# An attention and feed-forward kernel: keys and values of the first context projected apart, a new order of loads and first stacking transfers, and the last block's end in two halves of 256 tokens

## The chip, the cores and the metric

The kernel runs on one core of one Trainium2 chip. TensorE (PE) multiplies into PSUM, VectorE (DVE), ScalarE (ACT) and GpSimd (POOL) work beside it, and SyncE (SP) mostly issues transfers; ACT and POOL issue some too. The engines go through their own lists of instructions in order and meet at semaphores. The metric is the device time of one execution in microseconds (us); less is better.

## The reference

A cross-attention over a short context, added to x, then a gated feed-forward step with a shift by one token, added again. Cut to what matters:

```python
# B=4 sequences of N=1024 tokens, C=256, context M=154, H=16 heads of D=16
def xattn(x1, x2):                                   # x1 = layernorm(x), x2 = context
    q = layernorm(heads(x1 @ Wq.T), ln_g, ln_b) * SCALE
    k = layernorm(heads(x2 @ Wk.T), ln_g, ln_b)
    v = heads(x2 @ Wv.T)
    return merge(softmax(q @ k.T) @ v) @ Wp.T + bp
def ffn(x):                                          # x_prev: x one token earlier, 0 for the first
    xr = mu_r * x + (1 - mu_r) * x_prev
    xk = mu_k * x + (1 - mu_k) * x_prev
    return sigmoid(xr @ W_r) * (square(relu(xk @ W_k)) @ W_v)
x = x + xattn(layernorm(x), context)
x = x + ffn(layernorm(x))
```

## The kernel before, in words

**Tiling.** The 4096 tokens are taken in 8 blocks (`BLOCKS`) of 512 tokens (`T`), two blocks to a sequence and so to a context. A block has four tiles of 128 tokens (`J`); the 256 features are two chunks of 128 (`KC`), and the 16 heads are four groups (`GROUPS`). Everything is written out by hand: each engine has one function with its list, and `rounds` runs `one_round(t, ...)` for the eight blocks. A round attends block t, `prepare`s block t + 1 (its norm, queries, and with an odd block the next context's keys), and `finish`es block t − 1 (projection, second norm, feed-forward). The last round has nothing to prepare.

**Start.** Before the rounds stands a prologue. SP loads x (`load_x`), `aux` (mu, the head norm's weights, `bp` and an identity matrix for transposes), and the context `cx` (`load_context`); ACT issues the weights, keys and values first in one transfer (`wkv_in`), then `WQ`, then the rest. DVE takes the mean of each head out of the weights of keys and of queries (`centred`), the queries being done second. PE then projects keys and values of the first context together, 8 products of 512 columns into the two banks of `ps_w` (`keys`, L352), transposes the normalized x (L305), projects the queries (L312), and once DVE has worked out the heads' norms and placed the values (`place_values`, L912 and L914, into `vm` and `vr`), transposes queries and keys. Queries are held as a high and a low part (`qh`, `ql`), which SP and POOL copy into the stacked tile `xq`, 12 transfers of 32 rows: high, high again, low, for four pairs r of heads each (`stack_queries`, L249; the second high copy is POOL's for block 0, L1248). The first group of heads needs r = 0 and 1. Then come the scores for the maxima (`score_units`, L392, with DVE's L967), their transposes (L399), and the rounds.

**Attention in a round.** For each group: exact scores (`attend`, L413 and L417), exponentials (ACT, L684), weighting of values (`weigh_values`, L425 and L428), a copy of the sums to SBUF (L688), their transposes (`values_transposed`, L436), and a division (`divide`, L983 and L985, into `on`).

**End of a block.** `on` is transposed (`o_transposed`, L305), split in high and low parts (ACT L693, DVE L993), and projected by `project_parts`: three fp32r products in place of one in f32, 12 for each half of the tokens (L321 to L323). DVE adds the residual (L1000) and takes the row statistics (L866, L870), POOL the reciprocal deviation (`rstd`, L1167 to L1170), ACT and DVE normalize (L598, L1149); PE transposes (L305), ACT copies (L700) and scales the shifted copy (L708), DVE mixes (L1008). PE makes keys (L465) and gate (L312); ACT squares and makes a tanh (L726), turns it into a gate (L737), splits the squares (L732, with DVE's L1155, or POOL's L1201 in rounds); PE multiplies by the values' weights, again in parts (L321 to L323); DVE, or POOL in rounds (L1208), joins all (L1018, L1159). For the last block nothing else is left to do beside this chain, and it stands after the last round, all 512 tokens at a time but for the projections, which go by halves of the tokens into two banks of `ps_w`.

## Time and profile before

| | before |
|---|---|
| time, median of 3 runs | 506.6 us (503.33 to 506.81) |
| time of the profiled execution | 503.34 us |
| its span, first to last instruction | 501.5 us |
| PE busy (matmul) | 418.4 us (83%) |
| DVE busy | 327.9 us (65%) |
| ACT busy | 285.6 us (57%) |
| POOL busy | 121.2 us (24%) |
| mean granted clock of PE | 0.93 |

The span leaves out 1.84 us of the profiled execution's own time. Busy shares are averages over a start, eight rounds and an end, which have different limits; the chain of waits, followed back from the last instruction, says at each place what the time hangs on.

### The profile page before, as it was taken

The numbers are of one execution on the slowest core, as the hardware profiler recorded it, in microseconds if no ns is written. First come the engines' busy times: TensorE is split into PE (matmuls) and PEld (weight loads), VectorE is DVE, ScalarE is ACT, GpSimd is POOL, SyncE is SP. The second block draws the span as 40 slices with busy tenths as digits, with TensorE's granted clock in tenths as the row PEclk, the third lists the DMA queues.
The fourth block names the chain that finished last, engine by engine and source line by source line (L and its number), as shares of the span: only waits on it lengthen the run. The fifth ranks groups of instructions, "written<-read, shape, count | busy, mean of one in ns | idle before, by whom it ended". The sixth has DMA issues, their size and how long they took to land.

```text
span 501.5 us, 6404 instructions
## 1 busy us (share of the span) xinstructions
PE 418.4 (83%) x2096; PEld 266.2 (53%) x2096; DVE 327.9 (65%) x916; ACT 285.6 (57%) x547; POOL 121.2 (24%) x153
## 2 busy tenths in 40 slices
PE   3445888997889999997999899997999899899556
PEld 1333543465375756574566656563667456545434
DVE  5763376459975785479965866589966856642423
ACT  2533354428584687457574776376674966466143
POOL 4033301004532303216421304118231132102200
PEclk9865799799899999999999999998999999889959
DMA  6141005000501141112301150114102141000101
GB/s 226 40 99 28 16 31 128 14 20 26 126 3 44 45 95 35 56 45 45 84 1 45 44 128 3 54 44 103 27 3 85 25 105 44 1 3 1 44 0 42
DMA packets 16516, 25.18 MB, mean 50 GB/s; under 512 B 2244, under 2 KB 8772, under 8 KB 16484
## 3 DMA queue, kind: packets, MB, share of 16 engines
q1 hardware_dynamic: 14436, 18.75, 15.4%
q0 software_dynamic: 1232, 4.20, 2.6%
q10 hardware_dynamic: 816, 1.84, 1.0%
q8 instruction: 17, 0.28, 0.2%
q14 instruction: 15, 0.12, 0.1%
HBM read 7.40 MB, written 4.19 MB: 23 GB/s over the span
## 4 chain that ended last, share of the span: by engine, by line
PE 60%; ACT 15%; DVE 15%; DMA 4%; issue 3%; SPq 2%; POOL 0%; DVEq 0%; POOLq 0%; ACTq 0%
PE ps_w L312 8%; PE ps_b L392 7%; PE ps_w L465 7%; PE ps_o L428 5%; PE ps_o L425 5%; ACT e L684 5%; PE ps_a L413 4%; PE ps_w L305 3%; PE ps_w L352 3%; PE ps_w L321 3%; PE ps_w L323 3%; PE ps_w L322 3%; DVE nmax L967 3%; PE ps_a L417 2%; SPq L249 2%
## 5 line engine op out<-in xcount | busy, mean ns | idle before, releaser
L967 DVE TENSOR_REDUCE nmax<-ps_b 128x2 f32<-128x308 f32 x256 | 110.2, 471 | 49.9 <-PE ps_b L392 46.2
L392 PE MATMUL ps_b<-kb,xq 98*128 98x308 f32 x256 | 86.5, 399 | 15.5 <-DVE nmax L967 7.9
L684 ACT ACTIVATE e<-ps_a 128x512 f32<-128x512 f32 x160 | 84.8, 612 | 10.4 <-PE ps_a L413 5.3
L392 PEld LDWEIGHTS ps_b<-kb,xq 98*128 98x128 f32 x256 | 48.5, 202 | 56.9 <-DVE nmax L967 33.7
L413 PE MATMUL ps_a<-xq,kb 102*128 102x512 f32 x128 | 47.6, 453 | 14.0 <-ACT e L684 9.4
L688 ACT ACTIVATE osb<-ps_o 128x512 f32<-128x512 f32 x32 | 19.1, 597 | 52.8 <-PE ps_o L428 52.8
L465 PE MATMUL ps_w<-xk,w 128*128 128x512 f32 x64 | 37.8, 725 | 6.2 <-DVE ql L902 3.2
L1201 POOL TENSOR_TENSOR qh<-xd,ot 128x1024 fp32r<-128x1024 f32 x7 | 16.5, 2355 | 97.7 <-ACT ot L732 79.1
L1167 POOL TENSOR_TENSOR nm<-mv,minus_one 128x4 f32<-128x4 f32 x17 | 3.3, 196 | 151.5 <-DVE mv L870 151.5
L983 DVE RECIPROCAL rl<-ps_o 128x16 f32<-128x16 f32 x32 | 8.2, 255 | 47.4 <-PE ps_o L436 47.3
L413 PEld LDWEIGHTS ps_a<-xq,kb 102*128 102x128 f32 x128 | 23.0, 193 | 28.7 <-ACT e L684 19.5
L425 PE MATMUL ps_o<-e,vr 128*128 128x512 f32 x64 | 36.4, 651 | 0.9 <-ACT e L684 0.9
L677 ACT ACTIVATE ct<-ps_b 8x512 f32<-8x512 f32 x32 | 18.8, 587 | 31.5 <-PE ps_b L399 31.5
L428 PE MATMUL ps_o<-e,vm 128*32 128x512 f32 x256 | 36.2, 640 | 0.0
L312 PE MATMUL ps_w<-w,xr 128*128 128x256 f32 x128 | 30.2, 380 | 0.0
L1208 POOL TENSOR_TENSOR rt<-rt,x 128x512 f32<-128x512 f32 x14 | 17.9, 1278 | 50.1 <-DVE rt L1018 50.1
L312 PE MATMUL ps_w<-w,x1t 128*128 128x256 f32 x112 | 27.2, 385 | 0.1
L312 PEld LDWEIGHTS ps_w<-w,xr 128*128 128x128 f32 x128 | 23.2, 190 | 3.4 <-issue 0.7
L465 PEld LDWEIGHTS ps_w<-xk,w 128*128 128x128 f32 x64 | 13.7, 227 | 18.9 <-issue 14.5
L312 PEld LDWEIGHTS ps_w<-w,x1t 128*128 128x128 f32 x112 | 20.6, 189 | 4.7 <-ACT x1t L613 1.9
L352 PE MATMUL ps_w<-w,cx 128*128 128x512 f32 x32 | 16.2, 652 | 8.2 <-DMA cx<-context 8.2
L714 ACT ACTIVATE xd<-ps_w 128x512 f32<-128x512 f32 x16 | 9.7, 603 | 22.6 <-PE ps_w L465 22.6
(167 smaller groups left out, 875.9 us busy)
## 6 DMA issues: line engine op xcount, KB each, us to landing
xq<-qh SPq DMA_DIRECT2D x60, 128.0 KB, 2.4
x_in<-x SPq DMA_DIRECT2D x9, 512.0 KB, 3.5
xq<-ql SPq DMA_DIRECT2D x32, 128.0 KB, 2.4
out<-rt POOLq DMA_DIRECT2D x7, 512.0 KB, 3.4
w<-weights ACTq DMA_DIRECT2D x1, 1024.0 KB, 6.8
xq<-ct SPq DMA_DIRECT2D x64, 8.0 KB
cx<-context SPq DMA_DIRECT2D x4, 154.0 KB, 2.7
w<-weights ACTq DMA_DIRECT2D x1, 512.0 KB, 5.2
```

What stands on the lines that cost most here:

```text
L312: last = pe.matmul(home[:, hf, C * (j % 2):C * (j % 2) + C], src[:, kc, P * j:P * j + P], w[:, kc, weight, :], start=(kc == 0), stop=(kc = ...
L352: last = pe.matmul(ps_w[:, ch, :], cx[:, kc, P * ch:P * ch + P], w[:, kc, WK:WV + 1, :].rearrange("p a b -> p (a b)"), start=(kc == 0), st ...
L392: pe.matmul(ps_b[:, u % 2, 0:2 * M].rearrange("p (a m) -> p a m", a=2), xq[0:ROW_MAX, par, g, P * j:P * j + P], kb[0:ROW_MAX, t // 2 % 2, ...
L413: done = pe.matmul(ps_a[:, n % 3, :], kb[0:ROWS, t // 2 % 2, h // 2, h % 2, 0:M0], xq[0:ROWS, par, h // 2, :], start=True, stop=True)
L425: pe.matmul(ps_o[:, :], vr[:, t // 2 % 2, gr, :], e[:, (5 * gr + 4) % 10, :], start=True, stop=False, skip_group_check=True)
L428: last = pe.matmul(ps_o[SLOT * k:SLOT * k + SLOT, :], vm[:, t // 2 % 2, 4 * gr + k, :], e[:, (5 * gr + k) % 10, :], start=False, stop=True ...
L465: last = pe.matmul(ps_w[:, hf, :], w[:, kc, FK, P * hf:P * hf + P], xk[:, kc, :], start=(kc == 0), stop=(kc == KC - 1))
L677: nc.scalar.activation(ct[:, :], ps_b[0:8, 0, :], ACT.Copy).then_inc(ct_copied, 1)
L684: nc.scalar.activation(e[:, n % 10, :], ps_a[:, n % 3, :], ACT.Exp).then_inc(e_ready, 1)
L688: nc.scalar.activation(osb[:, :], ps_o[:, :], ACT.Copy).then_inc(o_copied, 1)
L967: dve.tensor_reduce(nmax[:, u // 2, 2 * (u % 2):2 * (u % 2) + 2], ps_b[:, u % 2, 0:2 * M].rearrange("p (a m) -> p a m", a=2), AX_X, ALU.ma ...
L1208: pool.tensor_tensor(rt[:, half], rt[:, half], x2[:, half], ALU.add).then_inc(out_ready, 1)
```

## The change

**Start.** The weights of keys, queries and values come in three transfers, in that order. On SP the context is now ahead of `aux`, which comes in three pieces: identity, then mu and norm weights, and after the second x the part with `bp`. `first_keys` projects the keys alone (8 products of 256 columns); `first_values` does the values into `ps_o` behind the keys' transposes, and DVE places them behind the next block's statistics. SP's first eight stacking transfers go by pairs of heads: high and low of r = 0, 1, then of r = 2, 3. POOL's four stay.

SP's list at the start, before (`x_in`, `aux_sb` and `cx` are the loads, `xq<-osb` rows of ones, `xq<-qh` and `xq<-ql` the stacking transfers):

```order
L235 DMA x_in<-x 128x4x256
L272 DMA aux_sb<-aux 128x420
L239 DMA cx<-context 128x2x154 [waits zeroed]
L277 DMA xq<-osb 2x8x512 [waits ones_made]
L277 DMA xq<-osb 2x8x512
L235 DMA x_in<-x 128x4x256 [waits cx_in]
L249 DMA xq<-qh 32x2x512 [waits qh_ready]
L249 DMA xq<-qh 32x2x512 x3
L249 DMA xq<-ql 32x2x512 [waits ql_ready]
L249 DMA xq<-ql 32x2x512 x3
```

And the stacking transfers of the changed kernel, behind its loads:

```order
L305 DMA aux_sb<-aux 128x256
L272 DMA xq<-qh 32x2x512 [waits qh_ready]
L272 DMA xq<-qh 32x2x512
L272 DMA xq<-ql 32x2x512 [waits ql_ready]
L272 DMA xq<-ql 32x2x512
L272 DMA xq<-qh 32x2x512 x2
L272 DMA xq<-ql 32x2x512 [waits ql_ready]
L272 DMA xq<-ql 32x2x512
```

The first pair's last transfer is the fourth of SP's eight where it was the sixth.

PE's list from the last keys' transposes (`ksr`) to the first maxima (L392 before, L436 now), before:

```order
L370 MATMUL ps_a<-aux_sb,ksr 102x128 [waits kt_copied,ks_ready]
L370 MATMUL ps_a<-aux_sb,ksr 102x128 x3
L392 MATMUL ps_b<-kb,xq 128x308 [waits kt_copied,ones_placed,stacked01_pool,stacked01]
L392 MATMUL ps_b<-kb,xq 128x308
L392 MATMUL ps_b<-kb,xq 128x308 [waits b_read] x6
```

and in the changed kernel:

```order
L414 MATMUL ps_a<-aux_sb,ksr 102x128 [waits kt_copied,ks_ready]
L414 MATMUL ps_a<-aux_sb,ksr 102x128 x3
L398 MATMUL ps_o<-w,cx 128x256 [waits kt_copied,wv_in]
L398 MATMUL ps_o<-w,cx 128x256 x3
L436 MATMUL ps_b<-kb,xq 128x308 [waits kt_copied,ones_placed,stacked01_pool,stacked01]
L436 MATMUL ps_b<-kb,xq 128x308
L436 MATMUL ps_b<-kb,xq 128x308 [waits b_read] x6
```

The eight products of the values stand between the last transposes and the first scores (two chunks of four; a row that ends in x3 stands for one half of a loop where the rest has merged into the row before it).

**End.** In the last round, PE transposes the first two groups' `on` (`end_o_transposed(0)`) ahead of the previous block's second gate product, ACT copies it, and PE does its half of the projection (`end_out_projection(0, .)`) between two scores; the previous block's `ffn_values(1)` moves ahead of the last `values_transposed`. After the round everything goes by halves of 256 tokens, the last block's projection and values are plain f32 products (no split, no high and low), and the tanh is turned into a gate in DVE's two joining instructions. ACT's list after its last `osb` copy, in the changed kernel:

```order
L857 ACTIVATE x1t<-ps_a 128x256 [waits end_ot_ready]
L857 ACTIVATE x1t<-ps_a 128x256
L863 ACTIVATE xn<-x2,nb,rs 128x256 [waits rs2_ready] x2
L868 ACTIVATE x2t<-ps_a 128x2x256 [waits end_xt_ready]
L877 ACTIVATE xk<-x2t,rest 128x256 [waits end_xt_copied]
L877 ACTIVATE xk<-x2t,rest 128x256
L877 ACTIVATE xr<-x2t,rest 128x256 [waits end_xt_copied]
L877 ACTIVATE xr<-x2t,rest 128x256
```

The first half's copy L868 stands behind both halves' norms L863, as it did behind both norms before; then the same list of copy and scalings comes for the second half, and after it square, tanh, square, tanh by halves, where one copy of 1024 columns (L732) and one gate of 1024 columns (L737) are gone.

The diff, cut:

```diff
+
+            def stack_first_queries():
+
+                sp.wait_ge(qh_ready, KC)
+                for pairs in range(2):
+                    for row, src in ((ROW_HI, qh[:, :, :].bitcast(F32)), (ROW_LO, ql)):
+                        if src is ql:
+                            sp.wait_ge(ql_ready, KC)
+                        for r in (2 * pairs, 2 * pairs + 1):
+                            sp.dma_start(xq[row:row + 32, 0, r:G:4, :].bitcast(F32),
+                                         src[32 * r:32 * r + 32, :, :]).then_inc(stacked[pairs], 16)
...
             load_x(0, 0)
-            sp.dma_start(aux_sb[:, :], aux).then_inc(aux_in, 16)
             sp.wait_ge(zeroed, 1)
             load_context(0)
+            sp.dma_start(aux_sb[:, AUX_ID:AUX], aux[:, AUX_ID:AUX]).then_inc(aux_in, 16)
+            sp.dma_start(aux_sb[:, 0:AUX_BP], aux[:, 0:AUX_BP]).then_inc(aux_in, 16)
...
-            stack_queries(0, 0)
+            sp.dma_start(aux_sb[:, AUX_BP:AUX_ID], aux[:, AUX_BP:AUX_ID]).then_inc(bp_in, 16)
+            stack_first_queries()
...
             def q_transposed(t):
+                if t == 0:
+                    pe.wait_ge(kf_copied, 1)
                 for hf in range(2):
...
+            def first_keys():
+                pe.wait_ge(cx_in, 16)
+                for ch in range(2):
+                    for kc in range(KC):
+                        last = pe.matmul(ps_w[:, ch, 0:C], cx[:, kc, P * ch:P * ch + P], w[:, kc, WK, :],
+                                         start=(kc == 0), stop=(kc == KC - 1))
+                    last.then_inc(kp_ready, 1)
+
+            def first_values():
+                pe.wait_ge(wv_in, 16)
+                pe.wait_ge(kt_copied, 4)
+                for ch in range(2):
+                    for kc in range(KC):
+                        last = pe.matmul(ps_o[:, C * ch:C * ch + C], cx[:, kc, P * ch:P * ch + P], w[:, kc, WV, :],
+                                         start=(kc == 0), stop=(kc == KC - 1))
+                last.then_inc(v0_ready, 1)
...
+            def end_o_transposed(hf):
+
+                pe.wait_ge(on_ready, GROUPS * LAST + 2 * hf + 2)
+                home = ps_a[:, 0, :] if hf else ps_b[:, 1, :]
+                for j in range(J):
+                    last = pe.transpose(home[:, P * j:P * j + P], on[:, j, P * hf:P * hf + P], ident)
+                last.then_inc(end_ot_ready, 1)
+
+            def end_out_projection(kc, half):
+
+                for j in (2 * half, 2 * half + 1):
+                    last = pe.matmul(ps_b[:, half, C * (j % 2):C * (j % 2) + C], x1t[:, kc, P * j:P * j + P],
+                                     w[:, kc, WP, :], start=(kc == 0 and j == 2 * half), stop=(kc == 1),
+                                     skip_group_check=True)
+                if kc == 1:
+                    last.then_inc(y_ready, 1)
...
+            def end_gate(half):
+                pe.wait_ge(end_xr_ready, half + 1)
+                end_rows(xr, FR, END_GATE[half], half, end_r_ready)
+
+            def end_values(half):
+                pe.wait_ge(end_kact_ready, half + 1)
+                end_rows(xd, FV, END_VALUES[half], half, end_kv_ready)
...
+                if not prepare:
+                    pe.wait_ge(ct_copied, GROUPS * (t + 1))
+                    end_o_transposed(0)
                 if finish:
                     ffn_gate(t - 1, 1)
...
                 attend(t, par, 15, 18)
+                if not prepare:
+                    pe.wait_ge(end_ot_copied, 1)
+                    end_out_projection(0, 0)
+                    end_out_projection(0, 1)
...
+                if finish and not prepare:
+                    ffn_values(t - 1, 1)
                 values_transposed(t, 3)
-                if finish:
+                if finish and prepare:
                     ffn_values(t - 1, 1)
 
             pe.wait_ge(centred, 1)
...
-            keys(0)
-            pe.wait_ge(aux_in, 16)
+            first_keys()
+            pe.wait_ge(aux_in, 32)
             pe.wait_ge(xn1_ready, 1)
             for hf in range(2):
                 transpose_tiles(xn, hf, x1t_ready, home=ps_a)
@@ -570,23 +674,27 @@
             for hf in range(2):
                 project_rows(x1t, WQ, hf, q_ready, home=ps_b)
             q_transposed(0)
...
             keys_transposed(0, 0, 4)
+            first_values()
             score_units(0, 0, 0, 0, 0, UNITS - 1)
             maxima_transposed(0)
             rounds(one_round)
-            last = BLOCKS - 1
-            o_transposed(last)
-            for hf in range(2):
-                free(hf)
-                out_projection(last, hf)
-            pe.wait_ge(xn2_half_ready, 1)
-            x2_transposed(last)
-            for hf in range(2):
-                ffn_keys(last, hf)
-            for hf in range(2):
-                ffn_gate(last, hf)
-            for hf in range(2):
-                ffn_values(last, hf)
+            end_o_transposed(1)
+            for half in range(2):
+                pe.wait_ge(end_ot_copied, 2 + half)
+                end_out_projection(1, half)
+            end_x2_transposed(0)
+            end_x2_transposed(1)
+            end_keys(0)
+            pe.wait_ge(gated, 2 * LAST + 2)
+            end_gate(0)
+            end_keys(1)
+            pe.wait_ge(x2_ready, 2 * (LAST + 1))
+            end_values(0)
+            end_gate(1)
+            end_values(1)
 
 
...
+                    if b == 0:
+                        act.wait_ge(zeroed, ZEROED)
...
+            def end_ot_first():
+                act.wait_ge(end_ot_ready, 1)
+                nc.scalar.activation(x1t[:, 0, :], ps_b[:, 1, :], ACT.Copy).then_inc(end_ot_copied, 1)
+
+            def end_ot_second():
+                act.wait_ge(end_ot_ready, 2)
+                for half in range(2):
+                    rows_ = slice(HT * half, HT * half + HT)
+                    nc.scalar.activation(x1t[:, 1, rows_], ps_a[:, 0, rows_], ACT.Copy).then_inc(end_ot_copied, 1)
...
+            def end_norm2(half):
+
+                act.wait_ge(rs2_ready, LAST + half + 1)
+                j = 2 * half
...
+            def end_scale(half, mixed, begun):
+                first = KC if mixed is xr else 0
+                act.wait_ge(end_xt_copied, half + 1)
+                rows_ = slice(HT * half, HT * half + HT)
+                for hf in range(KC):
+                    nc.scalar.activation(mixed[:, hf, rows_], x2t[:, 1, hf, rows_], ACT.Copy,
+                                         scale=rest[:, first + hf:first + hf + 1]).then_inc(begun, 1)
...
+            def end_squares(half):
+
+                act.wait_ge(end_k_ready, half + 1)
+                squares = xd[:, :, HT * half:HT * half + HT]
+                nc.scalar.activation(squares, END_KEYS[half].rearrange("p (a m) -> p a m", a=KC),
+                                     ACT.Relu).then_inc(end_relu_ready, 1)
+                act.wait_ge(end_relu_ready, half + 1)
+                nc.scalar.activation(squares, squares, ACT.Square).then_inc(end_kact_ready, 1)
...
+                if not prepare:
+                    end_ot_first()
...
-            act.dma_start(w[:, :, WK:WV + 1, :], weights[:, :, WK:WV + 1, :]).then_inc(wkv_in, 16)
-            act.dma_start(w[:, :, WQ, :], weights[:, :, WQ, :]).then_inc(wq_in, 16)
+            for weight, landed in ((WK, wk_in), (WQ, wq_in), (WV, wv_in)):
+                act.dma_start(w[:, :, weight, :], weights[:, :, weight, :]).then_inc(landed, 16)
...
+            end_ot_second()
+            end_norm2(0)
+            end_norm2(1)
+            end_x2_copy(0)
+            end_scale(0, xk, end_xk_begun)
+            end_scale(0, xr, end_xr_begun)
+            end_x2_copy(1)
+            end_scale(1, xk, end_xk_begun)
+            end_scale(1, xr, end_xr_begun)
+            end_squares(0)
+            end_tanh(0)
+            end_squares(1)
+            end_tanh(1)
...
+            def end_output(half):
+
+                dve.wait_ge(end_gate_ready, half + 1)
+                dve.wait_ge(end_kv_ready, half + 1)
+                dve.scalar_tensor_tensor(half_of(rt, half), half_of(rt, half), 1.0, END_VALUES[half],
+                                         ALU.add, ALU.mult).then_inc(end_gated, 1)
+                dve.wait_ge(end_gated, half + 1)
+                dve.scalar_tensor_tensor(half_of(rt, half), half_of(rt, half), 0.5, half_of(x2, half),
...
+                if b == 0:
+                    dve.wait_ge(v0_ready, 1)
+                    main, other = ps_o[:, 0:C], ps_o[0:M1, C:2 * C]
+                else:
+                    dve.wait_ge(kf_copied, b + 1)
+                    main, other = ps_w[:, 0, C:2 * C], ps_w[0:M1, 1, C:2 * C]
...
             scale_first_keys()
-            dve.wait_ge(zeroed, ZEROED)
-            place_values(0)
...
             norm1_statistics(1, 1, 1)
+            dve.wait_ge(zeroed, ZEROED)
+            place_values(0)
             maxima(0, 0, UNITS - 1)
             split_maxima(0)
             rounds(one_round)
...
+            end_residual(0)
+            end_statistics(0)
+            end_residual(1)
+            end_statistics(1)
+            end_norm2(0)
+            end_norm2(1)
+            end_mix(0, xk, end_xk_begun, end_xk_ready, AUX_MU_K)
+            end_mix(0, xr, end_xr_begun, end_xr_ready, AUX_MU_R)
+            end_mix(1, xk, end_xk_begun, end_xk_ready, AUX_MU_K)
+            end_mix(1, xr, end_xr_begun, end_xr_ready, AUX_MU_R)
+            end_output(0)
+            end_output(1)
...
+            def end_rstd(half):
+                pool.wait_ge(mv2_ready, LAST + half + 1)
+                steps = Steps(pool, p2_steps, 2 * (LAST + half))
+                tiles = slice(2 * half, 2 * half + 2)
+                pool.tensor_tensor(nm[:, 1, tiles], mv[:, 1, tiles, 0], minus_one[:, tiles], ALU.mult)
+                steps.then(pool.tensor_tensor(ve[:, 1, tiles], mv[:, 1, tiles, 1], eps[:, tiles], ALU.add))
+                steps.then(pool.tensor_tensor(rs[:, 1, tiles], ve[:, 1, tiles], minus_half[:, tiles], ALU.pow))
+                pool.tensor_tensor(nb[:, 1, tiles], nm[:, 1, tiles], rs[:, 1, tiles], ALU.mult).then_inc(rs2_ready, 1)
...
-            rstd(1, BLOCKS - 1, mv2_ready, rs2_ready, p2_steps)
+            end_rstd(0)
+            end_rstd(1)
```

## Rows read from the trace of the kernel before

**Rows 1.** The page: the span, and the granted clock in 40 slices.

```profile
span 501.5 us, 6404 instructions
PEclk9865799799899999999999999998999999889959
```

**Rows 2.** Windows: length, busy us of each engine (instructions), granted clock, DMA share, GB/s.

```profile
0.00:56.00 56.00, 28.45 (x94) 17.36 (x94) 30.96 (x105) 21.18 (x52) 19.47 (x44) 0.73 0.30 88
227.00:284.00 57.00, 50.60 (x270) 32.84 (x268) 45.49 (x125) 36.32 (x71) 21.60 (x19) 0.97 0.19 48
455.00:502.00 47.00, 29.96 (x151) 21.31 (x149) 14.73 (x30) 18.05 (x29) 7.25 (x8) 0.83 0.07 23
```

**Rows 3.** Chain of waits, start of the kernel: start us, us, what.

```profile
1.78 6.28 DMA cx<-context
8.19 5.40 PE ps_w L352 x8
...
21.82 0.33 DVE vm L912
...
30.71 0.65 SPq L249
...
35.38 3.88 DMA xq<-ql
...
40.50 0.64 PE ps_b L392
```

**Rows 4.** Timeline, start: start, us, engine, line, what, count, idle before.

```profile
6.78 0.76 DVE L1106 SCALAR_TENSOR_TENSOR w<-wsum,w 128x256 f32<-128x256 f32 x2
15.82 3.69 PE L312 MATMUL ps_b<-w,x1t 128*128 128x256 f32 x16 [1.37 <-ACT x1t L613]
22.99 1.28 DVE L885 TENSOR_REDUCE qst<-ql 128x32 f32<-128x512 f32 x2
39.97 0.86 DVE L967 TENSOR_REDUCE nmax<-ps_b 128x2 f32<-128x308 f32 x2 [5.30 <-PE ps_b L392]
```

**Rows 5.** Windows, PE alone: length, busy (instructions), granted clock, DMA share, GB/s.

```profile
28.00:32.00 4.00, 3.89 (x19) 0.50 0.00 0
32.00:33.00 1.00, 1.00 (x8) 0.94 1.04 205
35.50:55.50 20.00, 12.59 (x30) 0.50 0.20 42
489.00:490.00 1.00, 1.00 (x3) 0.74 0.00 0
```

**Rows 6.** Chain of waits, end of the kernel.

```profile
464.33 0.60 ACT osb L688
...
464.98 0.66 PE ps_o L436 x4
...
483.58 6.62 PE ps_w L465 x8
490.20 3.47 PE ps_w L312 x16
```

**Rows 7.** Timeline, end.

```profile
465.96 0.42 DVE L985 TENSOR_TENSOR on<-ps_o,rl 128x256 f32<-128x256 f32 x1
...
466.85 0.60 PE L305 MATMUL ps_w<-aux_sb,on 128*128 128x128 f32 x4
...
467.88 1.27 POOL L1208 TENSOR_TENSOR rt<-rt,x 128x512 f32<-128x512 f32 x1 [3.15 <-DVE rt L1018]
...
473.76 1.40 DVE L866 BATCH_NORM_STATS2 st<-x 128x6 f32<-128x256 f32 x4
...
475.67 0.19 POOL L1167 TENSOR_TENSOR nm<-mv,minus_one 128x4 f32<-128x4 f32 x1 [5.43 <-DVE mv L870]
...
477.42 1.09 ACT L598 ACTIVATE xn<-x,nb,rs 128x256 f32<-128x256 f32 x2 [8.27 <-POOL nb L1170]
...
481.27 1.33 ACT L708 ACTIVATE xk<-x2t,rest 128x512 f32<-128x512 f32 x2
...
498.26 0.69 DVE L1159 TENSOR_TENSOR rt<-rt,x 128x512 f32<-128x512 f32 x1
```

132 lines of the change are left out of this document (90 added, 42 removed).

## The prediction

> **What bounds the kernel now.** I read the page first, for the span and the granted clock, then windows over the whole span, then the chain of waits at both ends, and the timeline beside it for what the chain passes by. The page gives 501.5 us and a clock that is full or nearly so in the middle and lower at the two ends [rows 1]. The windows say why the ends matter: in a stretch of 57 us in the middle PE has 50.6 us of work, in the first 56 us 28.5, and in the last 47 us 30.0 [rows 2]. In the middle PE is the bound, in the order in which its list stands, and nothing of that order changes before the last round. So what the start gains should reach the end whole: the rounds follow from data and not from a time of day. At both ends the kernel is one long chain that goes from engine to engine, and there every step counts.
>
> At the start the chain waits for the context until 8.06, multiplies for 5.40 us by two weights at once, goes through DVE (values placed from 21.82 on), and from 30.71 to 39.26 through SP's issues and the landing of a stacking transfer, behind which the first maximum starts at 39.97 [rows 3, 4]. At the end it goes from the last sums' copy at 464.33 over projection, norm, keys (483.58), gate and values to 498.95, and the last store closes the span 2.55 us later [rows 6, 7].
>
> **The start, step by step.** The keys' products need the context and the centred weights. DVE has the latter at 6.78 + 0.76 = 7.54 [rows 4], and its own list ahead of that is unchanged. The context lands at 8.06 behind `aux`, which now comes after it; I let it come early enough and PE start at 7.6: gain 0.6. Bounds: nothing, if other transfers take the place of `aux`; not more than 0.65, since DVE is next.
>
> The products: 8 of 512 columns took 5.40. At the clock of 0.50 such a product takes 6.62 / 8 = 0.83, so one of 256 columns 0.42 [rows 6]; the first rows of the kernel have that pace too. Eight take 3.4, with the last one's latency 3.6: keys end at 11.2 for 13.59. With the 0.6 that is 2.4 us for everything that hangs on the keys: the copies, DVE's chain of norms, the key scaling.
>
> DVE's five copies of values stood on that chain from 21.82 to 22.99 [rows 3, 4] and now come later: 1.2 more. The query norms (L885) start at 22.99 − 3.6 = 19.4. Are the queries there? PE's 16 products took 3.69 [rows 4] and start behind the keys' end, the transposes and two copies, at about 13.5; with the two copies by ACT they are ready at about 18.3. Slack 1.1, if the clock is full by then. So `qh` is complete at 30.71 − 3.6 = 27.1.
>
> Stacking: no transfer's data moves before 32.0 (DMA share 0.00 up to there), 1.3 us after SP's first issue, and all twelve have passed by 39.3: 7.3 us for 12, 0.61 each [rows 3, 5]. SP's first pair was sixth of eight in its queue, and landed with the rest. Now four of SP's and, beside them, POOL's four go first: 8 × 0.61 = 4.9 behind 27.1 + 1.3, so 33.3, for 39.26 − 3.6 = 35.7. Gain 2.4. Bounds: 0 if all twelve still have to pass, 3.6 if only the six that the first scores wait for do. I take the middle one, as POOL's four are issued side by side with SP's. The DMA page (the Trainium skill, "DMA: Bandwidth & Descriptors", section "Queues, rings and completion order") says that an engine takes turns between the queues that have work, packet by packet; by that rule POOL's four share with SP's first four and eight must pass, 33.3, while without sharing the six would be through at 32.1. The chain's landing at 39.26 with twelve in flight agrees.
>
> What is late next: the values' eight products now stand ahead of the first scores. They wait for the fourth copy of keys, at about 30.0. At full clock they take 8 × 0.22 = 1.7 (3.47 / 16, [rows 6]), at half 3.4. Then DVE places them, 1.2, ahead of its first maximum: 33.0 or 34.6. The other way, scores from 33.3 make the first maximum possible at 34.0. PE had the full clock from about 32.05, 4 us after it had begun the transposes at 28.1 [rows 5]; shifted by 3.6 that is 28.5, ahead of the values. So the transfers still decide, first maximum at 34.0, gain 6.0; with the half clock 5.4. I take 5.8.
>
> The TensorE page (the Trainium skill, "TensorE: Matmul & The Clock Gate", Part 4, on PE-mode transpose) says that transposes do not count as PE being busy for the clock. By it the values would run at 1.2 GHz and the start gain 5.4. The trace speaks against it: in 28 to 32 PE did nothing but transposes, at 0.50, and in 32 to 33 the clock is 0.94.
>
> **The end, step by step.** Added in the last round, where PE's work stands in a line: four transposes, 0.60, and four products of 256 columns, 0.87. All behind moves by 1.5; the last sums are weighted at 465.8 for 464.3 [rows 6, 7]. From there, in the new order:
>
> - the previous block's twelve products of `ffn_values(1)`, 1.4 (they stood behind the transposes), while ACT copies the sums: 467.1. Transposes 0.66 and division 0.75 (to 466.38 from 465.64 [rows 6, 7]): 468.55.
> - four transposes, 469.25. A copy of 256 columns: between half of 0.60 and all of it, 0.4. Two products of the second chunk, 0.9 with issue and latency: 470.55. DVE must also wait for POOL's last addition, since `x2` is written over: DVE's product for it (L1018) comes behind the division, to 469.3, and POOL takes 1.27 [rows 7]: 470.6, just the same.
> - residual 0.7, two statistics 0.7, two aggregates 0.3: first half 472.4, second 474.1. From POOL's start to the norm's start is 477.42 − 475.67 = 1.75 [rows 7]; the operations are small, so a half costs as much, and POOL does one after the other: 474.2 and 476.0.
> - ACT's copy of the first half's transposes stands behind its norm of the second half: 476.0 + 0.6 = 476.6, copy to 477.2. Two scalings of 256 columns: 1.33 / 2 = 0.67 was one of 512 [rows 7], so 0.33 to 0.67, I take 0.4. Then DVE's mix, 0.4 as L1106's pair has it [rows 4]: first keys at 478.6 for 483.58. Gain 5.0. The halves of the norm buy nothing; the gain is the projection done before and the missing splits.
> - PE then has six pieces of four products of 256 columns (keys, gate, keys, values, gate, values): 1.7 each at half clock, 0.87 at full. Before, keys, gate and the values' 24 products in parts took from 483.58 to 497.5. The clock is half at the start of this, as PE hardly works from 471 on; it rose about 5.9 us after 483.58 (0.74 in 489 to 490 [rows 5]) and 4 us after 28.1. I take 5: three pieces at half, three at full: 478.6 + 5.1 + 2.6 = 486.3. Bounds: 484.9 and 488.9. ACT beside it: copy, eight scalings and the first square end at about 482.1, ahead of the first values at 483.7; the second square at 485.2, in time.
> - DVE joins each half in two passes of 0.69: 487.8, and 2.55 to the end: 490.4.
>
> So the end gains 501.5 − 490.4 = 11.1.
>
> **Sum.** Span 501.5 − 5.8 − 11.1 = 484.6; with the 1.84 around it 486.4, against 503.34 for that execution. Two of the three runs lie 3.3 higher. I don't know what separates them, so I put half of it on: 488.0.
>
> **Rivals.**
> - *The first round runs at full clock.* The stretch 35.5 to 55.5 was all at 0.50 with 12.59 us of PE work [rows 5]: PE had nothing between the transposes' end and the landing. Now the values fill that gap. For it: the gap is only 1.5 us. Against: scores and maxima alternate, PE 0.64 and DVE 0.5 to a pair [rows 3, 4], and much of that is waiting. At most half of 12.6 falls away; half of that, 3 to 4 us: 484.
> - *The clock is half longer at both ends.* Queries at half clock would take 3.7 more, of which 1.1 is slack; values in the start 0.6; the end's six pieces all at half, 2.5 more: 488.0 + 5.7, about 493.5. For it: with keys of half the length PE begins the queries after less work, and a short wait comes between. Against: it rose after 4 us of work at 28.1.
> - *The start's transfers give nothing.* The context lands no sooner and twelve transfers pass as before: 0.6 + 2.4 lost, 491.
> - *No faster.* The clock falls once more in every middle round. In the middle window 0.97 stands for one short fall of that kind [rows 2]; four products of 512 columns at half instead of full cost 1.7 more (0.83 for 0.43 each). To eat 16.9 takes ten such falls in seven rounds. Nothing in the middle is moved against itself, so this has little for it: 503 or more.
> - *The change does not do what it says*: the last block's halves wait for each other so that ACT, not PE, sets the end, each piece behind eight scalings and two copies. I counted ACT's list above with 1.6 us to spare; doubled costs of its 256-column pieces (0.67 for 0.4) would add 2.2 before the first square and about 1 in all: 489, within the forecast.
>
> **How the numbers follow.** The forecast with both ends as priced: 0.63, with its own range 485 to 491. Full clock in the first round, 484: 0.13. Half clock longer, 493.5: 0.12. Start's transfers give nothing, 491: 0.09. No faster: 0.03. Range 483 to 493, which leaves out the last, half of the half-clock case and the far side of the full-clock case. A measurement of this kernel can tell about 1%, 5 us, from no change. All cases but the last lie below 501.5; I give 0.02 to several of the losses coming together. Faster 0.95, same 0.03, slower 0.02.
>
> **What would show each step.** In the changed kernel: first keys' products at 7.6 and their end at 11.2; DVE's L885 counterpart at 19.4; SP's first stacking issue at 27.1; first maximum at 34.0; rounds in the middle with the same distances as before; last sums' copy 1.5 later against its round's start; first keys of the end 12.8 us behind that copy's start (478.6 − 465.8); the last DVE instruction 9.2 behind the first keys. It would be wrong if the context or `wv_in` landed late, if DVE's placing of values held up the maxima by more than 0.6, or if the end's clock did not rise within 6 us.

## The result and the profile after

| | before | after |
|---|---|---|
| time, median (lowest to highest) | 504.98 us (503.33 to 506.81) | 492.96 us (492.75 to 495.60) |
| executions | 4 | 4 |
| ratio to the kernel before, 95% interval | | 0.9756 (0.9715 to 0.9796) |
| the profiled execution's own time | 503.34 us | 492.85 us |
| its span | 501.5 us | 491.0 us |

The changed kernel is 12.0 us faster by the medians and 10.5 by the two profiled executions. The forecast was 488.0 with a range of 483 to 493. The time lies in the range by 0.04 us, and 5.0 above the number; against the sum for the profiled execution (486.4) it is 6.4 more. In the experiments below, an execution more than 1.5% above the fastest of its kernel counts as slow, and the ratios leave it out. The page, the counterpart of [rows 1], shows the clock lower at the start, again in the seventh and eighth slice, and near the end:

```profile
span 491.0 us, 6413 instructions
PEclk9875896899999999999999999999999999999979
```

The windows over start, middle and end (the columns of [rows 2]):

```profile
0.00:56.00 56.00, 31.98 (x124) 21.43 (x125) 32.69 (x112) 23.27 (x56) 19.60 (x44) 0.79 0.30 88
212.00:269.00 57.00, 48.73 (x277) 32.66 (x275) 45.76 (x124) 35.41 (x68) 19.29 (x18) 1.00 0.19 48
440.00:491.00 51.00, 39.49 (x178) 27.77 (x178) 19.21 (x46) 24.95 (x46) 8.26 (x12) 0.93 0.07 22
```

**The start.** The chain of waits after, with the places of [rows 3] (the keys' products, DVE's first query norm, SP's first stacking issue, the landing that released the scores, the first maximum):

```profile
7.61 3.58 PE ps_w L389 x8
...
19.41 1.20 DVE qst L1088 x2
...
27.05 0.66 SPq L272
...
29.21 4.87 DMA xq<-ql
...
34.58 0.49 DVE nmax L1174
```

The first maximum stands at 34.58 where [rows 4] has 39.97, a gain of 5.39. Two rows of the timeline show the values placed in time, 1.5 us ahead of it:

```profile
29.81 1.96 PE L398 MATMUL ps_o<-w,cx 128*128 128x256 f32 x8
...
32.22 0.88 DVE L1122 COPY vr<-ps_o 26x64 f32<-26x64 f32 x4
```

**The middle.** SP's loads of x mark the rounds, as each waits for the same buffer in its own round. Before, the third to the ninth stand at 60.87, 110.70, 167.46, 219.56, 276.13, 328.28 and 384.83; after, the first two and the last of these stand so:

```profile
56.01 0.38 SPq L249 DMA_DIRECT2D x_in<-x  x1
108.21 0.39 SPq L249 DMA_DIRECT2D x_in<-x  x1
...
382.59 0.38 SPq L249 DMA_DIRECT2D x_in<-x  x1
```

So the lead over before is 5.39 at the first maximum, 4.86 at the third load, 2.49 at the fourth, and 2.24 at the ninth. Most of the loss, 2.4 us, falls in one round, and windows of PE (columns as in [rows 5]) say where: the granted clock is half in two stretches. Before, that round had one such stretch, at 86.7 to 93.6.

```profile
68.00:73.00 5.00, 4.06 (x18) 0.93 0.40 87
73.00:79.00 6.00, 5.83 (x19) 0.50 0.88 191
79.00:82.00 3.00, 1.34 (x8) 0.99 0.01 4
82.00:89.00 7.00, 6.68 (x18) 0.54 0.01 3
```

The same weighting of values, first in the timeline after and then before, at half and at full clock:

```profile
74.29 2.08 PE L471 MATMUL ps_o<-e,vr 128*128 128x512 f32 x2 [0.17 <-ACT e L794]
76.30 1.94 PE L474 MATMUL ps_o<-e,vm 128*32 128x512 f32 x8
```

```profile
78.57 1.13 PE L425 MATMUL ps_o<-e,vr 128*128 128x512 f32 x2 [0.17 <-ACT e L684]
79.62 1.07 PE L428 MATMUL ps_o<-e,vm 128*32 128x512 f32 x8
```

Later the balance turns: from the ninth load to the last sums' copy (464.33 before, 461.56 after) it is 79.50 us before and 78.97 after, though the last round has gained work; before had a fall of the clock there, 434.9 to 441.7, and after had none. The last sums' copy but one, after and then before, tells the two apart:

```profile
449.60 0.60 ACT L798 ACTIVATE osb<-ps_o 128x512 f32<-128x512 f32 x1 [1.21 <-PE ps_o L474]
```

```profile
454.28 0.60 ACT L688 ACTIVATE osb<-ps_o 128x512 f32<-128x512 f32 x1 [1.21 <-PE ps_o L428]
```

From there to the last copy, at full clock in both, it is 11.96 us after and 10.05 before: the added work costs 1.91. Ahead of it, from the ninth load, it is 67.01 and 69.45: before's fall cost 2.44.

**The end.** The timeline after, from the last sums' copy through the six pieces of PE to the last work of DVE, the counterpart of [rows 6, 7]:

```profile
461.56 0.60 ACT L798 ACTIVATE osb<-ps_o 128x512 f32<-128x512 f32 x1 [1.72 <-PE ps_o L474]
...
469.98 0.60 ACT L863 ACTIVATE xn<-x,nb,rs 128x256 f32<-128x256 f32 x1 [4.31 <-POOL nb L1380]
471.69 0.60 ACT L863 ACTIVATE xn<-x,nb,rs 128x256 f32<-128x256 f32 x1 [1.10 <-POOL nb L1380]
...
474.29 3.78 PE L558 MATMUL ps_o<-xk,w 128*128 128x256 f32 x8 [0.83 <-DVE xk L1066]
477.87 2.18 PE L565 MATMUL ps_a<-w,xr 128*128 128x256 f32 x8
479.88 1.89 PE L558 MATMUL ps_w<-xk,w 128*128 128x256 f32 x8
...
485.06 1.89 PE L565 MATMUL ps_b<-w,xd 128*128 128x256 f32 x8
...
487.78 0.69 DVE L1078 SCALAR_TENSOR_TENSOR rt<-rt,x 128x512 f32<-128x512 f32 x1
```

The keys come 12.73 us behind the copy (12.8 was forecast), the last work of DVE ends at 488.47, 14.18 behind the keys (9.2 forecast), and 2.53 us remain (2.55). The place to look at is the count at the end of the rows: a piece of four products in the code is eight records of PE, not four.

| stretch, profiled executions | before | after | gain |
|---|---|---|---|
| to the first maximum | 39.97 | 34.58 | 5.39 |
| to the ninth load of x | 344.86 | 348.01 | −3.15 |
| to the last sums' copy (1.91 of work added) | 79.50 | 78.97 | 0.53 |
| to the first keys of the end | 19.25 | 12.73 | 6.52 |
| to the end of the last DVE work | 15.37 | 14.18 | 1.19 |
| to the end of the span | 2.55 | 2.53 | 0.02 |

### The profile page after: what moved, and what is told of

The parts are those of the page before. It is cut to its first block, busy times and chain, and to the rows that moved or that the text cites. A ratio compares the mean times of both kernels' runs of the same rounds, so it can differ in the third digit from the quotient of the medians.

```text
span 491.0 us, 6413 instructions
## 1 busy us (share of the span) xinstructions
PE 412.8 (84%) x2096; PEld 267.7 (55%) x2096; DVE 325.8 (66%) x918; ACT 285.1 (58%) x550; POOL 122.4 (25%) x157
## 4 chain that ended last, share of the span: by engine, by line
PE 58%; DVE 19%; ACT 16%; DMA 3%; issue 3%; SPq 0%; POOL 0%; DVEq 0%; POOLq 0%; ACTq 0%
PE ps_w L337 8%; PE ps_b L436 8%; PE ps_o L474 6%; PE ps_o L471 5%; ACT e L794 5%; PE ps_a L457 4%; DVE nmax L1174 3%; PE ps_w L346 3%; PE ps_w L511 3%; PE ps_w L330 3%; PE ps_a L461 3%; PE ps_w L348 3%; PE ps_w L347 3%; DVE xr L1215 2%; PE ps_w L379 2%
## 5 line engine op out<-in xcount | busy, mean ns | idle before, releaser
L436 PE MATMUL ps_b<-kb,xq 98*128 98x308 f32 x256 | 84.0, 390 | 16.8 <-DVE nmax L1174 13.2
L436 PEld LDWEIGHTS ps_b<-kb,xq 98*128 98x128 f32 x256 | 47.7, 199 | 56.6 <-DVE nmax L1174 38.4
L511 PE MATMUL ps_w<-xk,w 128*128 128x512 f32 x56 | 26.6, 597 | 3.2 <-DVE ql L1105 3.2
L337 PE MATMUL ps_w<-w,xr 128*128 128x256 f32 x112 | 26.6, 381 | 0.0
L443 PEld LDWEIGHTS ps_b<-aux_sb,cs 128*8 128x8 f32 x128 | 8.9, 87 | 25.1 <-DVE cs L1184 14.6
L443 PE MATMUL ps_b<-aux_sb,cs 128*8 128x128 f32 x128 | 20.0, 281 | 2.2 <-DVE cs L1184 2.2
L461 PE MATMUL ps_a<-xq,kr 102*128 102x512 f32 x64 | 21.7, 421 | 0.0
L337 PEld LDWEIGHTS ps_w<-w,xr 128*128 128x128 f32 x112 | 20.2, 190 | 2.4
```

What stands on the lines that cost most here:

```text
L337: last = pe.matmul(home[:, hf, C * (j % 2):C * (j % 2) + C], src[:, kc, P * j:P * j + P], w[:, kc, weight, :], start=(kc == 0), stop=(kc = ...
L436: pe.matmul(ps_b[:, u % 2, 0:2 * M].rearrange("p (a m) -> p a m", a=2), xq[0:ROW_MAX, par, g, P * j:P * j + P], kb[0:ROW_MAX, t // 2 % 2, ...
L443: last = pe.transpose(ps_b[0:8, 0, P * j:P * j + P], cs[:, j].rearrange("p g q -> p (g q)"), ident)
L461: done = pe.matmul(ps_a[:, n % 3, :], kr[0:ROWS, t // 2 % 2, g, :], xq[0:ROWS, par, g, :], start=(g == 2 * gr), stop=(g == 2 * gr + 1))
L511: last = pe.matmul(ps_w[:, hf, :], w[:, kc, FK, P * hf:P * hf + P], xk[:, kc, :], start=(kc == 0), stop=(kc == KC - 1))
```

## Experiments

Three groups of runs, each with the kernel before beside it on the same chip. Its medians were 507.34, 503.53 and 503.89 us, so times are compared within a group, or by their ratio to it, and steps by the traces. The changed kernel itself ran beside the third group only. Its ratio was 0.9756 at first and 0.9804 there, 2.4 us apart, so in the first two groups a difference of that size from the changed kernel is read from the traces alone.

### The start alone

The changed kernel with the end of before put back. In PE's list:

```diff
-            end_o_transposed(1)
...
-            end_values(1)
+            last = BLOCKS - 1
+            o_transposed(last)
...
+            for hf in range(2):
+                ffn_values(last, hf)
```

> Only the start of the change: new order of loads, keys and values apart, first stacking by pairs; the end is that of the kernel before. Theory A (the start gives what its own chain shows, and what the middle takes or gives back are falls of PE's clock that change from run to run): first maximum at 34.6 us as in the changed kernel, 5.4 ahead of the kernel before, and a time 3 to 8 us below before, 5.4 in the mean, the difference to 5.4 standing in rounds where the granted clock is 0.50. Rival B (something in the new start is late for the second round, such as a load or a transfer): 2.4 us are lost again between the third and the fourth load of x each time, with the clock at 1.00 there too or with a wait on a transfer, and the gain is 3.

Measured: 494.88, 501.67, 503.17 and 505.94 us. The median of all four is 502.42; the ratio, 0.9819 (0.9731 to 0.9906), is that of the two lower ones. The first maximum stands at 34.50, so the start gives what it gave above. But the four executions of this one program lie 11 us apart. Their spans and mean granted clocks are 493.1 at 0.958, 499.9 at 0.923, 501.4 at 0.920 and 504.1 at 0.920. The last, the longest, is the only one with a trace. In its trace PE's clock falls twice in the second round (72.0 to 78.8 and 82.2 to 92.5), then for 3.4 us each at 126.6, 242.7 and 345.1, for 10.2 at 433.8, and twice more from 471 on. Up to the last round its list is that of the changed kernel, whose trace has two falls in the second round and no other up to 471. What follows: the start's gain is real and whole at the first maximum. How much of it is seen at the end goes with falls of the clock, and the same list of instructions has more of them in one execution than in another. That these falls make the whole of the 11 us is not shown, as the three shorter executions left no trace.

### The end alone

The start of before, the new end. In PE's list (loads and stacking transfers are put back as well):

```diff
-            first_keys()
+            keys(0)
...
             keys_transposed(0, 0, 4)
-            first_values()
             score_units(0, 0, 0, 0, 0, UNITS - 1)
```

> Only the end of the change, on the start of the kernel before. Theory A (each f32 product is two instructions of PE, so a piece of the end is 1.73 us at full clock and not 0.87, and the last round takes 2.3 more and not 1.5): the last sums' copy to the end of the span takes 29.4 us, for 37.2 before, and 5.4 us are gained in all, less or more by 2.5 with the clock in the middle. Rival B (the forecast's prices: 24.6 us behind the copy): 11.1 gained.

Measured: 497.39 us (496.75 to 501.39), ratio 0.9818 (0.9771 to 0.9864). Its loads of x stand at 61.10 to 385.32, within 0.6 us of before's, with falls of the clock at the same places. The last sums' copy is at 466.60, 2.3 later than before; the span ends at 495.8, 29.2 behind it, for 37.2 before. Of the 2.3, 0.5 is there at the ninth load already; between the last two sums' copies it takes 11.96 us for 10.05, as above. So the end is worth 8.0 − 1.9 = 6.1 us here, and 37.2 − 29.5 − 1.9 = 5.8 in the changed kernel, not 11.1. The trace decides for theory A; the time alone would not. By its ratio the kernel is 9.2 us faster (6.9 to 11.6), more than A allowed. The profiled before, from which the 5.4 was reckoned, has 503.34 us, and this group's executions of it have a median of 507.34, so some 4 us of that lie in the executions of before and not in the end.

### The stacking transfers in the old order

```diff
-                for pairs in range(2):
-                    for row, src in ((ROW_HI, qh[:, :, :].bitcast(F32)), (ROW_LO, ql)):
...
-                        for r in (2 * pairs, 2 * pairs + 1):
+                for row, src in ((ROW_HI, qh[:, :, :].bitcast(F32)), (ROW_LO, ql)):
...
+                    for r in range(4):
```

> The changed kernel with the first stacking transfers in the old order (all high parts, then all low parts). By the forecast the first pair then lands 2.4 later, at most 3.6; by the trace of the changed kernel, where it landed at 34.09 instead of 33.3, 1.6 later: 35.7, and the first maximum at 36.2 for 34.58. Rival (the transfers share the engines so that the order does not matter): 34.1 and no loss. In the time 0 to 2.4 slower than the changed kernel, plus or minus the clock's 2.5.

Measured: 495.83 us (493.62 to 497.59), ratio 0.9768 (0.9721 to 0.9815); the time alone tells it from the changed kernel no more than its spread allows. The trace does. The issues start at 27.23, 0.18 later; the landing is at 35.89 instead of 34.09, and the first maximum at 36.38 instead of 34.58:

```profile
27.23 2.72 SPq L271 DMA_DIRECT2D xq<-qh  x4
...
36.38 0.49 DVE nmax L1173
```

The pairs are worth 1.6 to 1.8 us, not the 2.4 of the forecast and not nothing.

### Keys and values together again

The new loads and transfers are kept, the first context's products are one step again.

```diff
-            first_keys()
+            pe.wait_ge(wv_in, 16)
+            keys(0)
...
             scale_first_keys()
+            dve.wait_ge(zeroed, ZEROED)
+            place_values(0)
```

> The changed kernel with the first keys and values projected together again and placed where they were; loads and stacking stay new. If apart is worth what the forecast says: keys end at 13.0 instead of 11.2 (1.8 later), five copies of DVE are back on the chain (1.2), so first stacking issue at 30.0 for 27.05 and the first maximum 2.5 to 3.0 later than 34.58. Rival (the placing behind the statistics only moves the cost ahead of the first maximum): first maximum within 1.5 of 34.58.

Measured: 498.44 us (495.55 to 501.20), ratio 0.984 (0.9795 to 0.9885). The values' weights had landed, so the products begin at 7.71; but they take longer than in the kernel before:

```profile
7.71 6.56 PE L377 MATMUL ps_w<-w,cx 128*128 128x512 f32 x8 [7.71 <-DMA w<-weights]
```

[rows 3] has 5.40 for the same eight. PE had the half pace there for the first 3.5 us and the full one for the rest; here it kept the half pace up to the last record but one, 6.6 us in all. The first stacking issue is at 31.41 for 27.05 and the first maximum at 39.12 for 34.58: projecting the keys apart is worth 4.5 us in this execution, for the 2.5 to 3.0 expected. Of that, 1.2 (6.56 for 5.40) is the clock, which rose at 13.5 us here and at 11.7 in the kernel before; what is left, 3.3, is about what was expected (1.8 of products and 1.2 of copies).

### The end with half of its products

```diff
-                    for kc in range(KC):
+                    for kc in range(1):
```

in the keys and in the gate and values of the end.

> This kernel leaves out half of the computation of the last block's keys, gate and values (one of the two 128-row parts of each sum), so its time is a price and not a version. Theory A (the six pieces of the end were priced too low: each product of float32 is two instructions of PE, so a piece holds eight and takes 1.73 us at full clock and 3.5 at half, and PE's pieces one behind the other set the end): with half of them the first piece takes 1.8 to 1.9 instead of 3.78, the others 0.9 instead of 1.9, and from the first keys to the last work of VectorE it is 8.5 to 9.5 us instead of 14.2; the time falls by 4.5 to 5.5. Theory B (PE is not what sets the end: copies, scalings and squares of ScalarE between the pieces do): first keys to the last work of VectorE stays at 12 or more, and the time falls by at most 2.

Measured: 488.98 us (485.56 to 491.72), ratio 0.9702 (0.9634 to 0.9771). The first keys stand at 472.04 and DVE's last work at 480.45; its end is 9.1 behind the keys, for 14.18. That is 5.1 less, and what theory A gave. The pieces, the first two and the last:

```profile
472.04 2.07 PE L558 MATMUL ps_o<-xk,w 128*128 128x256 f32 x4 [0.83 <-DVE xk L1066]
473.90 1.91 PE L565 MATMUL ps_a<-w,xr 128*128 128x256 f32 x4
...
478.60 1.03 PE L565 MATMUL ps_b<-w,xd 128*128 128x256 f32 x4
```

With four records instead of eight, a piece has the length that the forecast gave it (from start to start 1.86 and 1.71 at half clock, 0.87 and 0.86 at full, for 1.7 and 0.87), and so has the stretch. ScalarE does not hold PE back even so. By the ratios the time fell by only 2.7 us (0.9702 for 0.9756), less than the 4.5 to 5.5 expected, or by 5.1 against the 0.9804 of the third group; the trace settles it.

### ScalarE's first half ahead of its second norm

```diff
             end_norm2(0)
-            end_norm2(1)
             end_x2_copy(0)
             end_scale(0, xk, end_xk_begun)
+            end_norm2(1)
```

> ScalarE copies and scales the first half ahead of the norm of the second. Theory A (the first half's copy stands behind the second half's norm, which waits for GpSimd's second statistic, and so the halves of the norm bought nothing): the first keys of the end start 0.8 to 0.9 us earlier, 11.9 behind the last sums' copy instead of 12.73, and the time falls by 0.9 if the second half keeps up. Theory B (the pieces that follow are bound by the second half's data, or by the clock, which rises at a given moment whenever the keys begin): first keys earlier by the same 0.8, but the last work of VectorE moves by less than 0.3, time unchanged.

Measured: 494.83 us (493.21 to 497.67), ratio 0.9806 (0.9744 to 0.9869). Both theories missed: the keys start later, 13.17 behind the sums' copy instead of 12.73.

```profile
472.76 1.05 PE L550 MATMUL ps_a<-aux_sb,xn 128*128 128x128 f32 x4 [3.19 <-ACT xn L863]
475.93 1.12 PE L550 MATMUL ps_a<-aux_sb,xn 128*128 128x128 f32 x4 [2.12 <-ACT xn L863]
476.84 3.31 PE L558 MATMUL ps_o<-xk,w 128*128 128x256 f32 x8
```

The second half's transposes stand ahead of the first keys in PE's list. They wait 2.12 us for the norm that was moved back, and the keys, whose data are there, wait behind them. I had moved the step on one engine and not looked at the list of the next.

### Products that nobody reads, at the end

```diff
+            pe.wait_ge(gated, 2 * LAST + 1)
+            filler(ps_w[:, 0, :], 3)
             end_x2_transposed(0)
+            filler(ps_w[:, 0, :], 1)
             end_x2_transposed(1)
+            filler(ps_w[:, 0, :], 1)
             end_keys(0)
```

> Products of 512 columns whose results nobody reads are added on PE: three ahead of the first half's last transposes, one between the halves, one behind. Theory A (the first keys run at the half clock only because PE had little to do in the 6 us ahead of them): the clock is 1.00 from the start of the keys on, the first piece takes 1.8 us instead of 3.78, and the time falls by 1.8 to 2.2. Theory B (the clock falls there all the same, or the added products delay the transposes): the first piece stays at 3.5 or more and the time is the same or up to 1 us longer.

Measured: 490.68 us (490.14 to 491.60), ratio 0.972 (0.9666 to 0.9773). The first rows of added products and the first two pieces:

```profile
467.09 2.74 PE L530 MATMUL ps_w<-w 128*128 128x512 f32 x6
...
474.10 1.99 PE L562 MATMUL ps_o<-xk,w 128*128 128x256 f32 x8 [0.43 <-DVE xk L1074]
475.93 1.89 PE L569 MATMUL ps_a<-w,xr 128*128 128x256 f32 x8
```

The keys' piece takes 1.99 for 3.78, and DVE's last work ends 12.15 behind the keys for 14.18: 2.0 us, theory A.

### Products that nobody reads, at the start

Two of 512 columns ahead of the first scores, a short one behind each score unit, and three more up to the first attends:

```diff
+                if t == 0:
+                    filler(ps_w[:, 0, :], 2)
...
-            score_units(0, 0, 0, 0, 0, UNITS - 1)
+            pe.wait_ge(ql_ready, 2)
+            pe.wait_ge(w_rest_in, 16)
+            filler(ps_w[:, 0, :], 2)
+            for u in range(UNITS):
+                score_units(0, 0, 0, 0, u, u)
+                filler_rows(ps_w[:, 0, 0:P], 1)
             maxima_transposed(0)
+            filler(ps_w[:, 0, :], 1)
```

> Products whose results nobody reads are added on PE in the gaps of the first round: two of 512 columns ahead of the first scores, a short one between score units, others in the first attends. Theory A (the first round runs at the half clock, 34.7 to 51.8 us in the changed kernel, because of the wait for the stacked queries and the sparse scores behind it; the rival in the forecast priced a full clock there at 3 to 4 us): no fall or a shorter one, and the third load of x starts 2 to 4 us earlier than 56.0; the time falls by as much. Theory B (the first round alternates between scores and maxima, and VectorE sets its pace): the clock is full but the load moves by less than 1 us. The falls of the clock further on (72 to 89 us) come from what the rounds do there; if they go as well, another 2.5 us are won.

Measured: 490.04 us (488.99 to 490.90), ratio 0.9704 (0.9649 to 0.9759). Windows of PE over the first round, of the changed kernel and then of this one, and this one's third load of x:

```profile
34.00:52.00 18.00, 14.16 (x36) 0.53 0.05 13
```

```profile
34.00:52.00 18.00, 15.53 (x79) 1.00 0.06 15
```

```profile
51.90 0.38 SPq L249 DMA_DIRECT2D x_in<-x  x1
```

The first maximum is at 34.43, as in the changed kernel (34.58). The load comes 4.1 us earlier than 56.01: the rival's price of 3 to 4 for a first round at full clock was right in size, though in the changed kernel itself it did not come about. The waits of the first round were not what set its pace, the half clock was: theory A. At the end 2.1 us are left in the profiled execution, since its trace has a fall at 428.5 to 435.4 where the changed kernel's had none; the ninth load, at 377.78, was still 4.8 ahead.

### The changed kernel once more

Unedited, as the reference of the last group.

> The changed kernel once more, with nothing edited, as the reference of this group and to see which falls of PE's clock come back. Theory A (a fall of the clock in the middle rounds is not fixed by the order of instructions, it comes where a gap of PE happens to meet it): the falls at 72 and 82 us are there or elsewhere in other number, and the ratio to the kernel before is 0.972 to 0.980. Theory B (the second round of this order always has these two falls): the same two falls at the same places within 1 us, and no other.

Measured: 494.75 us (493.01 to 497.63), ratio 0.9804 (0.9761 to 0.9846). Two of its loads of x:

```profile
56.17 0.38 SPq L249 DMA_DIRECT2D x_in<-x  x1
104.54 0.38 SPq L249 DMA_DIRECT2D x_in<-x  x1
```

The second round takes 48.37 us here and took 52.20 in the first trace. Its clock was half for 3.4 us here (72.9 to 76.3) and for 13.6 there; in the kernel before, the same round took 49.83 with 6.8. So a microsecond of half clock cost 0.35 to 0.43 in this round. The next round gives back 1.1 us of the 3.8 (57.77 for 56.64); why, no run shows. This trace has further falls at 127.5 to 130.9 and 431.3 to 438.1; from the ninth load (380.04) to the sums' copy (461.56) it takes 81.52 us where the first trace took 78.97. Theory A: the same program, other falls. Its six executions show too that the mean clock does not order the times by itself: one of 491.2 us has 0.941 and one of 494.6 has 0.945.

### Both sets of added products

The two edits above together.

> The added products of both earlier runs together, at the start and at the end, against the changed kernel alone. Theory A (their gains add: 4.1 us at the third load of x, 2.0 at the end): 5 to 6 us below the changed kernel in the same group, ratio to the kernel before about 0.966; first keys' piece 1.9 us, first and last load of x as in fill_start. Theory B (what the start gains is lost again in further falls of the clock in the middle rounds, as the run with the filled start alone lost 2.6 us near 428 us): only 2 to 3 us below.

Measured: 487.45 us (485.57 to 489.45), ratio 0.9657 (0.9617 to 0.9698): 7.3 us below the changed kernel of its group, and the lowest median of all versions. Its profiled execution's span is 483.8 for 491.4. The parts: 4.2 ahead at the third load (51.94 for 56.17), of which 1.4 are lost in the second round, where its fall was twice as long, and 0.2 behind it; 2.6 won from the ninth load to the sums' copy (78.93 for 81.52), where it had no fall; 2.4 from there to the end. So the two gains add, as in theory A. The 7.3 is more than its 5 to 6, and the falls between go either way: without the fall that only the changed kernel had behind the ninth load, the two spans would lie some 5 us apart.

### The order of the end, on PE as well

On top of both sets: ScalarE's order as above, and on PE

```diff
             end_x2_transposed(0)
-            filler(ps_w[:, 0, :], 1)
-            end_x2_transposed(1)
-            filler(ps_w[:, 0, :], 1)
+            filler(ps_w[:, 0, :], 2)
             end_keys(0)
+            end_x2_transposed(1)
```

> On top of fill_both, the order that reorder_end got only half: ScalarE copies and scales the first half ahead of the norm of the second, and PE multiplies the first keys ahead of the second half's transposes. Theory A (reorder_end failed because PE's second transposes stood ahead of the first keys and waited 2.12 us for the later norm): first keys 11.9 us behind the last sums' copy instead of 12.7 (13.17 in reorder_end). From there PE has the six pieces of 1.73 and now also the four transposes of 0.55, so of the 0.85 gained 0.3 remains: 0.3 us below fill_both. Theory B (the second half's data come too late behind it): the second keys wait, and the time is 0.3 us or more above fill_both.

Measured: 488.77 us (484.17 to 490.76), ratio 0.9668 (0.9622 to 0.9714). The keys start where theory A put them, 11.88 us behind the sums' copy (12.72 with the products alone), so the cause of the earlier miss is shown. But DVE's last work ends 25.15 behind that copy, for 24.87. The second keys now wait:

```profile
466.48 1.99 PE L566 MATMUL ps_o<-xk,w 128*128 128x256 f32 x8 [0.43 <-DVE xk L1085]
468.31 0.60 PE L558 MATMUL ps_a<-aux_sb,xn 128*128 128x128 f32 x4
...
471.06 1.99 PE L566 MATMUL ps_w<-xk,w 128*128 128x256 f32 x8 [0.42 <-DVE xk L1085]
```

Theory B in the trace, by 0.3 us; the times don't tell the two kernels apart. The 0.84 won at the first keys are spent on the transposes that now lie on PE's own path and on this wait.

### One more product in the second round

```diff
-                if t == 0:
-                    filler(ps_w[:, 0, :], 2)
+                if t <= 1:
+                    filler(ps_w[:, 0, :], 2 - t)
```

> On top of best_order, one more added product of 512 columns in the second round, in the gap ahead of its first attend. Theory A (the falls at 72 to 90 us follow from gaps of the second round, each costs about 2.5 us): no fall up to 100 us, the fourth load of x (102.2 in fill_start, which had one fall at 77) comes 2 us earlier. Theory B (the falls follow from something else, or the product only takes PE's time): a fall stays, and the load comes up to 0.9 us later.

Measured: 488.58 us (485.10 to 490.65), ratio 0.9677 (0.9630 to 0.9725). Its trace has a fall at 69.4 to 72.8, as the kernel without it has at 68.6 to 72.0, and the load behind that round comes 0.8 us later (100.97 for 100.18). Theory B, and no gain.

## Why the prediction was right and where it was wrong

**The direction and the mechanism held, the size of the end did not.** Both ends are chains, and both gained: the start 5.4 for the 5.8 forecast, the end 5.8 for 11.1. That the time still lies inside the range, by 0.04 us, is luck. The same kernel once more had a median of 494.75, outside it, and 1.6 of the 488.0 had been put on for a spread that the forecast could not explain. The start of the keys' products (7.6) and their end (11.2) are met by 7.61 and 11.19; L1088 at 19.33 for 19.4; the first issue at 27.05 for 27.1; the first keys of the end at 12.73 behind the copy for 12.8. Also met: the two halves' norms, which the forecast put 8.4 and 10.2 behind the copy, stand 8.42 and 10.13 behind it.

**The failed step is a term of the sum: the six pieces of the end.** The forecast gave a piece of four products "1.7 each at half clock, 0.87 at full". The price per record was right (3.47 / 16 = 0.22 at full clock); the number of records was not. One f32 product in the code is two instructions on PE: `L558 ... x8` for four calls. The other uses of the price counted records, as the trace prints them, and came out (the first keys 3.56, the first values 1.96); here I counted calls. In its place: 1.73 for a piece at full clock, 3.6 for the first. Six pieces from 474.29 take until 486.97, 12.7 us, for 7.7. That is all of the 5.0 us by which the stretch from the keys to DVE's last work was missed, and the kernel with half of the products has the forecast's 9.1. The sign was there before: what the account of the change calls the eight products of the values is four calls in the code, and PE's list shows them as one row and a row `x3`. The eight are records, and nothing in that list had merged. The Trainium skill, "Perfetto Trace Analysis", section "Engine Utilization", gives TensorE's output rate as 307.2 G elements per second and, in a footnote, "÷2 for FP32_LOW_HIGH". Taken for one record of 128 × 256 results, that is an estimate of 0.21 us, and the trace agrees with 0.22; taken for a product in the code it would give 0.85 for a piece of four, and the trace has 1.73.

**The same miscount, smaller, in the last round.** "Four products of 256 columns, 0.87" made the added work 1.5. The products are `x8` there too, 1.73, but part of that falls into a wait that PE had there anyway: the two last sums' copies are 11.96 us apart for 10.05, in every trace with the new last round, so all behind moved by 1.91.

**The clock at the end rose a little earlier than taken**, 4.1 us after the keys' start for 5 (half up to 478.4). It was the count that cost, not the clock.

**The start: 5.4 for 5.8.** The landing came at 34.09 for 33.3. The transfers' order is worth 1.6 to 1.8 by the run that undid it, for the 2.4 taken, within its bounds of 0 and 3.6. The rest of the gain stands.

**"What the start gains should reach the end whole" was too simple.** The order of the middle is the same, and still the third load's lead of 4.86 had shrunk to 2.24 at the ninth. Between this pair of executions the losses nearly cancel: −3.15 up to the ninth load (2.4 of it in the second round, with its falls), and 2.44 back behind it, where before had its own long fall. In other pairs they don't. By terms: start 0.4, middle 0.7, last round 0.4, and pieces 5.0 make 6.5, less 0.1 for the keys' start: the 6.4 between 486.4 and 492.85.

**The rivals.** A first round at full clock did not come about, and the run with added products shows both that it was to be had and its price, 4.1. A clock half longer at both ends names a time near the one measured (493.5; its terms add up to 493.7), but not its cause: the clock at the end rose sooner than forecast. The start's transfers giving nothing is refuted by the old order's 1.8. "No faster, the clock falls in every middle round" was right in kind and small in size: falls happened, for 2 to 3 us in the long cases. The chances of the five cases add up to 1.00, so the 0.02 for several losses together had nothing left to come from.

**On the clock and transposes.** The forecast weighed a rule of the Trainium skill, "TensorE: Matmul & The Clock Gate", Part 4, that transposes do not count as activity for the clock, and went by the trace. After the change PE has again nothing but transposes from 24.45 on, and the clock rises at the end of them, ahead of the values:

```profile
24.00:27.00 3.00, 2.55 (x12) 0.50 0.00 0
27.00:28.00 1.00, 1.00 (x7) 0.56 0.00 0
28.00:29.00 1.00, 0.93 (x9) 1.00 0.64 129
```

The values' eight records then take 1.96 us and not 3.4 to 3.6. By the rule their placing would have ended at about 34.6 instead of 33.1, just where the first maximum now stands. The measurement decides: after nothing but transposes the clock did rise here. The time would not have told the two apart, since the landing at 34.09 decided the first maximum either way.

**What stays open.** Why the middle rounds' clock falls in one execution and not in another of the same program. No run here controls it: with an added product in the second round the fall was still there, 0.8 us later. The places are not free, though. Beyond 100 us and up to 460, falls begin at 123 to 133 us in 11 of the 14 traces, at 234 to 243 in 6, at 343 to 354 in 5 and at 428 to 435 in 7, and otherwise once only, at 118. The waits of PE at such a place are the same with a fall and without: 1.6, 0.5, 1.1 and 1.6 us, from 119.5 on in the changed kernel's first trace, which has no fall there, and from 115.8 on in its second, which has one at 127.5. Open too is what each part of the new end is worth: no run takes the halves, the plain products and the early projection apart.

## What to carry to other kernels

Price a product by what the trace records for it, and check once how many records one call in the code makes: here two for a float32 product and one for a transpose. In a chain where PE waits and then must run, cheap products in the wait can pay for themselves (4.1 and 2.0 us here), as the next pieces then run at full clock. When a step is moved up on one engine, read the list of the engine that waits for it: the first keys stood behind transposes that were now late.
